# Combine weights of the last five experts spread over the partitions by transfers from DRAM, of the first three by products

## The diff under test

The turned weights are kept as exact single-precision rows as well (rows 24 to 31 of the bank), copied to SBUF by VectorE, stored to DRAM, and read back five times, each time one row into all 128 partitions. `h_weighted` of experts 4 to 8 takes its weights from these tiles in SBUF; experts 1 to 3 take them from PSUM as before. The first spread now waits for VectorE's copy too, since both use the same bank.

```diff
--- before.py
+++ after.py
@@ -32,6 +32,8 @@
 DOWN_AFTER = [2, 3]
 CROWS = 64
 LOW_ROWS = 32
+WHOLE_AT = 24
+BY_PRODUCT = 3
 E_HALVES = [slice(0, E // 2), slice(E // 2, E)]
 
 
@@ -219,7 +221,9 @@
         u_n = sf("u_n", [P, TILES, E])
         st_o, mv_o = sf("st_o", [P, TILES, 6]), sf("mv_o", [P, TILES, 2])
         ve_o, rs_o, shift_o = (sf(n, [P, TILES]) for n in ("ve_o", "rs_o", "shift_o"))
-        pick = sf("pick_sb", [P, EXPERTS, P], F32R)
+        pick = sf("pick_sb", [P, BY_PRODUCT, P], F32R)
+        comb_whole, comb_wide = sf("comb_whole", [CROWS, OWN]), sf("comb_wide", [P, EXPERTS - BY_PRODUCT, OWN])
+        comb_rows_dram = nc.dram_tensor("comb_rows_dram", (EXPERTS, OWN), F32, kind="Internal").ap()
         b_raw = sf("b_raw", [P, E])
         b_up = sf("b_up_parts", [P, E], F32R)
         ffn_only.close()
@@ -235,13 +239,11 @@
         d_bank = [*s_bank[0:3], *(t_bank[(after + i) % T_BANKS] for i in range(T_BANKS))]
         c_bank, u_bank = s_bank[3], [*t_bank, y_bank]
 
-        LAST_SPREAD = {UNITS - 2: DOWN_BUFS, UNITS - 1: DOWN_BUFS + 1}
-
         def down_bank(e):
             return d_bank[e % DOWN_BUFS]
 
-        def spread_bank(e):
-            return down_bank(LAST_SPREAD[e]) if e in LAST_SPREAD else c_bank
+        def combine_of(e):
+            return c_bank[:, :] if e <= BY_PRODUCT else comb_wide[:, e - BY_PRODUCT - 1, :]
 
         ld_eye, ld_halo, ld_x0, ld_meta, ld_x1, ld_xb, ld_bcol, ld_wo, ld_bo, ld_gate, ld_small = (sem(n) for n in ("ld_eye", "ld_halo", "ld_x0", "ld_meta", "ld_x1", "ld_xb", "ld_bcol", "ld_wo", "ld_bo", "ld_gate", "ld_small"))
         ld_x = [ld_halo, ld_x0, ld_meta, ld_x1, ld_xb, ld_xb]
@@ -267,6 +269,8 @@
         blank, warm_set = sem("blank"), sem("warm_set")
         d_full, g_ready, c_full, h_ready, hh_ready, hl_ready, up_done, lg_ready = (sem(n) for n in ("d_full", "g_ready", "c_full", "h_ready", "hh_ready", "hl_ready", "up_done", "lg_ready"))
         last_wu_lo, lgT_ready, lg_turned = sem("last_wu_lo"), sem("lgT_ready"), sem("lg_turned")
+        comb_kept, st_comb = sem("comb_kept"), sem("st_comb")
+        ld_comb = {e: sem(f"ld_comb{e}") for e in range(BY_PRODUCT + 1, UNITS)}
         u_full, var_out, rs_out, mean_out = (sem(n) for n in ("u_full", "var_out", "rs_out", "mean_out"))
         u_n_ready, summed = ([sem(f"{n}{j}") for j in range(TILES)] for n in ("u_n_ready", "summed"))
 
@@ -383,6 +387,11 @@
             wait_emptied(sp, ("out", TILES - 1))
             sp.wait_ge(x1_ready, TILES)
             sp.dma_start(b_raw[:, :], ins["b_up"]).then_inc(ld_up, 16)
+            sp.wait_ge(comb_kept, 1)
+            sp.dma_start(comb_rows_dram, comb_whole[WHOLE_AT:WHOLE_AT + EXPERTS, :]).then_inc(st_comb, 16)
+            sp.wait_ge(st_comb, 16)
+            for e in range(BY_PRODUCT + 1, UNITS):
+                sp.dma_start(comb_wide[:, e - BY_PRODUCT - 1, :], comb_rows_dram[e - 1].partition_broadcast(P)).then_inc(ld_comb[e], 16)
             out_tiles = out.rearrange("(t p) e -> t p e", p=P)
 
             last = TILES - 1
@@ -624,11 +633,11 @@
                 last.then_inc(comb_full, 1)
 
             def spread(e):
-                if e in LAST_SPREAD:
-                    pe.wait_ge(g_ready, LAST_SPREAD[e] + 1)
-                elif e > 1:
+                if e > 1:
                     pe.wait_ge(h_ready, e - 1)
-                nc.tensor.matmul(spread_bank(e)[:, :], pick[:, e - 1, :], combT[:, :], start=True, stop=True).then_inc(c_full, 1)
+                else:
+                    pe.wait_ge(comb_kept, 1)
+                nc.tensor.matmul(c_bank[:, :], pick[:, e - 1, :], combT[:, :], start=True, stop=True).then_inc(c_full, 1)
 
             def up(e, j):
                 tok = slice(j * P, (j + 1) * P)
@@ -678,11 +687,8 @@
                     pe.wait_ge(combT_ready, 1)
                     pe.wait_ge(ld_pick, 16)
                     spread(1)
-                if 0 < e < UNITS - 3:
+                if 0 < e < BY_PRODUCT:
                     spread(e + 1)
-                if e == UNITS - 4:
-                    for later in LAST_SPREAD:
-                        spread(later)
                 if e == 0:
                     pe.wait_ge(g_ready, DOWN_BUFS)
                 if e == 1:
@@ -1251,6 +1257,7 @@
                 steps.mark(nc.vector.tensor_tensor(comb[:, :, :], comb[:, :, :], total[:, :].unsqueeze(2).to_broadcast([P, TILES, n]), ALU.mult))
                 steps.wait()
                 steps.mark(nc.vector.tensor_copy(comb_rows[:, :, 0:n].bitcast(F32R), comb[:, :, :]))
+                steps.mark(nc.vector.tensor_copy(comb_rows[:, :, WHOLE_AT:WHOLE_AT + n], comb[:, :, :]))
                 steps.mark(nc.vector.tensor_copy(comb_rows[:, :, LOW_ROWS:LOW_ROWS + n].bitcast(F32R), comb[:, :, :]))
                 steps.wait()
                 nc.vector.tensor_tensor(comb_rows[:, :, n:2 * n], comb[:, :, :], comb_rows[:, :, 0:n], ALU.subtract).then_inc(comb_ready, 1)
@@ -1353,8 +1360,11 @@
             def h_weighted(e):
 
                 dve.wait_ge(g_ready, e + 1)
-                dve.wait_ge(c_full, e)
-                nc.vector.tensor_tensor(h_sb[:, e % BUFS, :], g_sb[:, e % DOWN_BUFS, :], spread_bank(e)[:, :], ALU.mult).then_inc(h_ready, 1)
+                if e <= BY_PRODUCT:
+                    dve.wait_ge(c_full, e)
+                else:
+                    dve.wait_ge(ld_comb[e], 16)
+                nc.vector.tensor_tensor(h_sb[:, e % BUFS, :], g_sb[:, e % DOWN_BUFS, :], combine_of(e), ALU.mult).then_inc(h_ready, 1)
 
             def h_low(e):
                 dve.wait_ge(hh_ready, e + 1)
@@ -1363,6 +1373,8 @@
 
             down_low(DOWN_BUFS)
             h_low(0)
+            dve.wait_ge(combT_ready, 1)
+            nc.vector.tensor_copy(comb_whole[:, :], c_bank[0:CROWS, :]).then_inc(comb_kept, 1)
             for e in range(1, UNITS - 3):
                 if e + DOWN_BUFS < UNITS:
                     down_low(e + DOWN_BUFS)
@@ -1407,8 +1419,8 @@
 def shape_constants():
 
     f = np.float32
-    pick = np.zeros((P, EXPERTS, P), f)
-    for e in range(EXPERTS):
+    pick = np.zeros((P, BY_PRODUCT, P), f)
+    for e in range(BY_PRODUCT):
         pick[[e, EXPERTS + e], e] = 1
     lower = np.broadcast_to(np.tril(np.ones((EXPERTS, EXPERTS), f), -1), (P, EXPERTS, EXPERTS)).copy()
     return dict(ident=np.eye(P, dtype=f), pick=pick, lower=lower)
```

## The computation

```python
x = x + _layernorm(attention(_layernorm(x)))         # windowed attention, 16 heads
hidden = _layernorm(x)                               # T x 512
probs = softmax(hidden @ gate_w.T)                   # T x 8
rw, sel = top_k(probs, 2)
rw = rw / rw.sum(axis=-1, keepdims=True)
combine = zeros((T, 8)).at[arange(T)[:, None], sel].add(rw)
down = einsum('td,ebd->teb', hidden, wd) + bd[None]  # 8 experts, width 128
h = _gelu(down) * combine[:, :, None]
expert_out = einsum('teb,edb->td', h, wu) + combine @ bu
shared = _gelu(hidden @ ws_d.T + bs_d) @ ws_u.T + bs_u
x = x + _layernorm(expert_out + shared)
```

## Baseline

| | before |
|---|---|
| time, median of 3 runs | 156.94 us (156.63 to 157.21) |
| profiled execution | 156.92 us, span of its slowest core 155.1 us |
| TensorE busy | 142.0 us (92%) |
| VectorE busy | 105.2 us (68%) |
| ScalarE busy | 89.4 us (58%) |
| GpSimd busy | 67.0 us (43%) |
| granted TensorE clock, mean of each core | 0.99 to 0.999 |

### One profiled run, no edit

The page is one execution under the profiler, slowest core; times in us unless marked ns, Lnnn a source line. Parts: engine busy times, 40 slices in busy tenths (PEclk is TensorE's granted clock), DMA queues, the critical chain, the costliest instruction groups (busy, mean ns, idle before and its releaser), DMA issues.

```text
span 155.1 us, 3203 instructions; the slowest of 8 cores (154.1 to 155.1 us)
## 1 busy us (share of the span) xinstructions
PE 142.0 (92%) x1150; PEld 113.9 (73%) x1150; DVE 105.2 (68%) x335; ACT 89.4 (58%) x238; POOL 67.0 (43%) x75
## 2 busy tenths in 40 slices
PE   6996997988999999998999999699999999999950
PEld 5765785865787767876666779699988888887840
DVE  1677599896764897669898679626948313458593
ACT  3067366889990777876898372044866326464240
POOL 0355994823665655800164175400493031450151
PEclk9999999999999999999999999999999999999997
DMA  5999950000000000089991000240000000000033
GB/s 143 173 288 321 332 162 2 0 2 4 4 0 0 0 4 4 0 252 299 304 330 42 0 4 0 68 135 6 0 0 0 0 4 0 0 0 0 0 135 136
DMA packets 4767, 12.24 MB, mean 79 GB/s; under 512 B 1024, under 2 KB 2048, under 8 KB 4368
## 3 DMA queue, kind: packets, MB, share of 16 engines
q1 hardware_dynamic: 4608, 11.51, 24.4%
q0 software_dynamic: 144, 0.52, 1.1%
HBM read 10.99 MB, written 1.05 MB: 78 GB/s over the span
## 4 chain that ended last, share of the span: by engine, by line
PE 63%; DVE 17%; ACT 6%; POOL 5%; issue 5%; DMA 2%; POOLq 1%; DVEq 0%; ACTq 0%
PE t_bank L638 10%; PE s_bank L614 8%; PE y_bank L507 5%; PE s_bank L469 5%; PE t_bank L614 5%; ACT probs L762 4%; PE t_bank L478 4%; PE t_bank L482 3%; PE y_bank L638 3%; PE t_bank L420 2%; PE t_bank L426 2%; PE t_bank L423 2%; DMA x_all<-early 2%; DVE s_bank L1155 2%; PE y_bank L517 2%
## 5 line engine op out<-in xcount | busy, mean ns | idle before, releaser
L762 ACT ACTIVATE probs<-s_bank,neg_max 128x208 f32<-128x208 f32 x64 | 27.4, 441 | 13.2 <-DVE neg_max L1155 9.6
L1155 DVE CUSTOM_DVE_ANT_0 s_bank<-s_bank,mask_sb 128x208 f32<-128x208 f32 x64 | 22.0, 406 | 4.7 <-PE s_bank L469 4.7
L1044 POOL TENSOR_TENSOR wu_lo<-wu_raw,wu_hi 128x512 fp32r<-128x512 f32 x8 | 10.9, 1357 | 25.9 <-ACT wu_hi L713 15.8
L469 PE MATMUL s_bank<-kT,qT 32*64 32x208 f32 x256 | 12.8, 359 | 2.2 <-ACT probs L762 1.6
L762 ACT ACTIVATION_READ_ACCUMULATOR probs<-s_bank,neg_max 128x1 f32 x64 | 13.5, 211 | 0.0
L614 PE MATMUL s_bank<-x2T_hi,wd_hi 128*128 128x256 f32 (+1 forms) x36 | 11.9, 330 | 0.0
L1357 DVE TENSOR_TENSOR h_sb<-g_sb,s_bank 128x512 f32<-128x512 f32 x8 | 5.4, 684 | 9.3 <-PE s_bank L631 9.3
L614 PE MATMUL s_bank<-x2T_lo,wd_hi 128*128 128x256 f32 (+1 forms) x36 | 11.5, 319 | 0.0
L614 PE MATMUL s_bank<-x2T_hi,wd_lo 128*128 128x256 f32 (+1 forms) x36 | 11.4, 318 | 0.0
L1146 DVE COPY pT_rest<-t_bank 80x512 f32<-80x512 f32 x16 | 10.7, 670 | 0.3 <-PE t_bank L482 0.3
L478 PE MATMUL t_bank<-ident_sb,probs 128*128 128x128 f32 x64 | 10.5, 287 | 0.3 <-ACT probs L762 0.3
(11 more groups left out here) (205 smaller groups left out, 393.6 us busy)
## 6 DMA issues: line engine op xcount, KB each, us to landing
wd_raw<-wd SPq DMA_DIRECT2D x1, 2304.0 KB, 11.4
wu_raw<-wu SPq DMA_DIRECT2D x1, 2304.0 KB, 18.1
w_raw<-early SPq DMA_DIRECT2D x6, 256.0 KB, 6.6
wo_raw_sb<-early SPq DMA_DIRECT2D x1, 1024.0 KB, 11.2
x_all<-early SPq DMA_DIRECT2D x3, 256.0 KB, 4.1
out_rows<-x_all SPq DMA_DIRECT2D x3, 256.0 KB, 2.1
cs_sb<-early SPq DMA_DIRECT2D x2, 272.0 KB, 7.7
x_all<-early SPq DMA_DIRECT2D x1, 512.0 KB, 8.0
```

The costliest lines, as they stand in the source:

```text
L469: last = nc.tensor.matmul(s_bank[g][h * HALF:(h + 1) * HALF, 0:WINDOW], qT[head, r, group, at:at + HALF], kT[head, WINDOW_AT[b]:WINDOW_AT[ ...
L762: nc.scalar.activation(probs[:, c % 2, g, :], s_bank[g][:, 0:WINDOW], ACT.Exp, bias=neg_max[:, c % 2, g:g + 1], scale=-1.0, accum_out=row_ ...
L1044: nc.gpsimd.tensor_tensor(wu_lo[:, e % BUFS, :], wu_raw[:, e, :], wu_hi[:, e % BUFS, :].bitcast(F32), ALU.subtract).then_inc(wu_lo_ready, 1)
L1155: nc.vector.tensor_tensor_reduce(out=s_bank[g][:, 0:WINDOW], in0=s_bank[g][:, 0:WINDOW], in1=mask_sb[:, c // REP, :], scale=-SCALE, scalar ...
```

## On the chip

The kernel now needs 1.5% more time.

The changed kernel took 159.39 us (median of 4 runs, 158.84 to 159.73) beside 156.83 us (median of 4 runs, 156.63 to 157.21) of the kernel before. It is 2.56 us slower. The ratio is 1.0153, 95% interval 1.0129 to 1.0176.

The account below looks back on a forecast made before the run. TensorE sets the end, but the VectorE path held by GpSimd starts `up(6, 0)` 1.2 us later; VectorE going first once would cost 0.4 us. The forecast lies between these two orders: 157.9 us, range 156.2 to 158.6 us.

Parts of the forecast that it names:

- The five spreads are worth 1.16 us on TensorE: TensorE's stream: three spreads cost 0.70 us, so taking five out saves about 1.16 us.
- The copy, the store and the transfers cost nothing: Ahead of expert 4: VectorE's copy runs during `down(6)` at no cost; 256 KB copies land in time, one took 2.7 us.
- Two operands in SBUF are held by GpSimd until its piece has ended and 0.55 us more: VectorE, `h_weighted` of experts 4 to 8: each starts as GpSimd begins a `wu_lo` and is held, as `wd_lo` was (1.80 us).
- The path beside TensorE has no slack before the change: Before `up(6, 0)`: `h_low(7)` ends at 141.09 us and TensorE starts `up(6, 0)` at 141.24, so no slack.
- `up(6, 0)` starts 1.2 us later: TensorE after `h_low(7)`: held `h_weighted` put the last `h_low` at 142.4 us, `up(6, 0)` 1.2 us later despite 1.16 us less work.
- The forecast order, GpSimd first each time: VectorE beside GpSimd, experts 4 to 7: `wu_lo` holds `h_weighted` each time, and `up(6, 0)` starts 1.2 us later.
- the other one, at 0.4 us: VectorE goes first once, at expert 4: everything comes 0.8 us sooner and the change costs 0.4 us.
- Without the hold the time is 156.3 us: Strongest rival: GpSimd doesn't hold `h_weighted`; spreads 4 and 5 saved whole, 6 to 8 in part; no separate chance given.
- The delay is the whole price: From `up(6, 0)` on: the sum counts its 1.2 us later start and has no term for TensorE's rate afterwards.

## Afterwards

### Why the prediction was right about the path and wrong about the size

The prediction was 157.9 us with a range of 156.2 to 158.6; measured were 159.39 us. The main cause, shown: `h_weighted` of experts 4 to 7, once it reads both operands from SBUF, waits for GpSimd's `wu_lo` and takes 1.8 us instead of 0.69. That makes `up(6, 0)` start 1.2 us later. The second cause is TensorE's stall there: with it ten of 32 cores in four executions had a mean clock of 0.985 to 0.988, and with it filled none of 40, which is worth 1.3 us of the 8-core time. With GpSimd's piece cut to one column the kernel took 155.67 us, faster than before the change; with the stall filled by eight products of zeros it took 158.16 us (ratio 1.0070), beside 159.39 us (ratio 1.0153) with the stall.

Point by point:

- *The five spreads are worth 1.16 us on TensorE.* Right. With GpSimd's piece of `wu_lo` cut to one column 1.23 us were saved.
- *The copy, the store and the transfers cost nothing.* Right: made but unread they gave 156.99 us beside 156.90 (ratio 0.9992 to 1.0031). The transfers landed after about 6 us instead of the 2.7 us that one of this size had, so this size was off. It cost nothing, as on the slowest core the last was issued at 119.3 us, none took over 6.4 us, and expert 4 asks for its own at 131.99 us.
- *Two operands in SBUF are held by GpSimd until its piece has ended and 0.55 us more.* Right. Four of the five `h_weighted` started while a `wu_lo` ran. The fifth, beside none, took 0.69 us. The Trainium skill, page "SBUF — State Buffer", section "Who interferes with whom", says that a VectorE instruction with two SBUF inputs contends with a GpSimd instruction that reads SBUF, and that one with at most one SBUF input doesn't. The trace agrees on both: about 1,790 ns against 687 ns.
- *The path beside TensorE has no slack before the change.* Right: `up(6, 0)` starts 0.15 us after `h_low(7)` ends in both kernels, also where TensorE plainly waits for it.
- *`up(6, 0)` starts 1.2 us later.* Right to the tenth: 13.23 us after `h_weighted(3)` instead of 12.01. The forecast order, GpSimd first each time, is the one that came; the other one, at 0.4 us, came on none of the eight cores of the profiled execution. Weighing it in took the stated time down to 157.9 from 158.1 us, which is 156.94 and the 1.2 us of the main order.
- *Without the hold the time is 156.3 us, as the spreads of experts 6 to 8 are saved only in part.* Too high: without the hold it took 155.67 us. `h_weighted(6)`, which no longer waits for a spread, then starts 5.99 us after `h_weighted(3)` instead of 9.01, and TensorE doesn't wait for `h_low(7)` at all.
- *The delay is the whole price.* This step failed. The prediction added up the path and put nothing for TensorE's rate after the stall, so it took it as it was before. The late start together with the earlier end of `up(5)` leaves TensorE idle for 1.8 us in the profile's count, and on core 1 the granted clock then was 0.50 for over 3 us (5.28 us for fifteen products instead of 3.68). The missing term is 1.3 us: 1.0153 against 1.0070 with the stall filled. Added to 158.1 us it gives 159.4. It rests on the filled stall and on the mean clocks; in the one profiled execution of the changed kernel it didn't set the time. The Trainium skill, page "TensorE: Matmul & The Clock Gate", Part 1, section "What's actually happening", says that the clock is gated by how busy the array has been recently, between 1.2 and 2.4 GHz. The trace of core 1 agrees, with a granted clock of 0.50 after the stall and 1.00 further on.
- *The range.* It ended at 158.6 because it spanned only the orders of VectorE and GpSimd. The metric is the slowest of eight cores, so a loss that strikes a few of them is paid almost whole in most executions. Cores also differ in what comes ahead: in the profiled execution, 158.84 us, the slowest core kept its clock. It reached `h_weighted(3)` 0.76 us later than the core shown of before, which is chance as far as the traces show, and core 1, with 1.6 us lost to the clock, ended 0.1 us ahead of it.

The first part of the loss, measured by itself (the operand moved, the spreads left in the stream unread), was 1.35 us by the medians, 158.25 beside 156.90 us, and 1.1 us by the ratio of 1.0070. There TensorE's idle time is 1.1 us and no core's mean clock is under 0.989. The changed kernel wasn't run beside these variants of it but before them, so that its clocks belong to the stall and not to that session rests on the comparison with the kernel before, which ran in both, and on the trace of core 1. Which cores lose the clock after a stall of 1.8 us, and why, stays open: in the changed kernel's profile all eight cores had it, and only core 1 lost its clock.

### What to carry to other kernels

Before moving an operand of a VectorE instruction from PSUM to SBUF, look at what GpSimd does at that moment: to take one product of 0.23 us from TensorE can cost VectorE 1.1 us, and the path that runs through VectorE may be the tighter one. A saving on the busiest engine is real only up to the next path that ends at the same wait; here that path had no slack. And when a sum ends in a new stall of TensorE, price its rate after the stall too; here, where the stall stayed, eight products that nobody reads kept the clock and gave back 1.3 us.

### What the runs showed of the hardware that was not expected

- After a stall that the profile counts as 1.8 us TensorE's clock was at 0.50 for more than 3 us on one of eight profiled cores, with products every 0.43 us instead of 0.23, and ten of 32 core executions had a low mean clock. After one of 1.1 us none of 32 had, and with the stall filled by products of zeros none of 40.
- VectorE and GpSimd, each with two pieces of work that reads two tiles in SBUF, held each other up: two `h_weighted` took 3.49 us and two `wu_lo` 2.98 us, instead of 1.29 and about 2.6.
- Five transfers that each read one 2 KB row of DRAM into 128 partitions took a median of 6.0 us to land on core 7, beside 2.7 us for a single transfer of 256 KB.
